# Reciprocals one expert earlier, v ahead of q, the decay through small transfers, the shared split behind q, and three of the first four token tiles normalised on VectorE

**Profiler page.** The page is one execution under the profiler, slowest core; times in us unless marked ns, Lnnn a source line. Parts: engine busy times, 40 slices in busy tenths (PEclk is TensorE's granted clock), DMA queues, the critical chain, the costliest instruction groups (busy, mean ns, idle before and its releaser), DMA issues.

```text
span 137.0 us, 2550 instructions
## 1 busy us (share of the span) xinstructions
PE 126.0 (92%) x830; PEld 108.0 (79%) x830; DVE 79.3 (58%) x159; ACT 54.3 (40%) x106; POOL 33.9 (25%) x57
## 2 busy tenths in 40 slices
PE   4978879999999998999999999999999899999940
PEld 1245446788888885999889899999999889999930
DVE  0777795794338999993635538374040404951763
ACT  4263888349696835325262222213131221600000
POOL 7603033023876000020201101201020010187730
PEclk9999999999999999999999999999999999999995
DMA  3664999999832101047794786988889366104672
GB/s 112 215 211 111 324 358 223 223 402 411 332 109 84 54 0 29 19 60 294 248 338 156 234 329 191 360 259 310 224 259 344 117 174 223 46 0 115 167 240 95
DMA packets 20052, 27.40 MB, mean 200 GB/s; under 512 B 1336, under 2 KB 16864, under 8 KB 20040
## 3 DMA queue, kind: packets, MB, share of 16 engines
q1 hardware_dynamic: 16232, 22.48, 51.9%
q0 software_dynamic: 1408, 3.58, 8.1%
q10 hardware_dynamic: 2400, 1.19, 2.9%
HBM read 19.90 MB, written 7.34 MB: 199 GB/s over the span
## 4 chain that ended last, share of the span: by engine, by line
PE 45%; DMA 28%; DVE 9%; issue 7%; POOL 6%; SPq 1%; DVEq 1%; ACT 1%; POOLq 0%
DMA sorted_rows<-yrow 15%; PE ps L1052 13%; PE ps L1068 7%; POOL q_sb L438 6%; DMA sgu<-_ffn_shared_gate_up_dram 4%; PE ps L291 4%; PE ps L289 4%; PE ps L290 4%; DMA wqkv<-in_L_attn_w_qkv_dram 3%; PE ps L918 3%; PE ps L931 3%; PE ps L924 3%; DMA q_sb<-sorted_rows,slot_row 3%; DMA x_sb<-in_L_attn_x_dram 2%; DVE yrow L793 2%
## 5 line engine op out<-in xcount | busy, mean ns | idle before, releaser
L1052 PE MATMUL ps<-xgT,gu 128*128 128x144 f32 x256 | 34.1, 286 | 0.7 <-DVE sgu L772 0.7
L1052 PEld LDWEIGHTS ps<-xgT,gu 128*128 128x128 f32 x256 | 32.5, 190 | 1.4 <-ACT xgT L513 1.1
L429 POOL DMA_DIRECT2D sorted_rows<-yrow x8 | 5.6, 701 | 61.3 <-DVE yrow L793 61.3
L801 DVE TENSOR_TENSOR wqkv<-rz,ps 128x288 f32<-128x288 f32 x16 | 7.2, 452 | 21.6 <-ACT rz L552 21.6
L1068 PE MATMUL ps<-wqkv,dn 128*128 128x144 f32 x128 | 17.7, 290 | 0.2 <-DVE wqkv L801 0.2
L1068 PEld LDWEIGHTS ps<-wqkv,dn 128*128 128x128 f32 x128 | 16.2, 190 | 0.4 <-DVE wqkv L801 0.4
L552 ACT ACTIVATE rz<-ps 128x288 f32<-128x288 f32 x16 | 6.6, 410 | 23.5 <-PE ps L1052 23.5
L289 PE MATMUL ps<-xT_hi,sgu_hi 128*128 128x512 f32 x32 | 12.8, 399 | 0.0
L290 PE MATMUL ps<-xT_lo,sgu_hi 128*128 128x512 f32 x32 | 12.5, 390 | 0.0
L291 PE MATMUL ps<-xT_hi,sgu_lo 128*128 128x512 f32 x32 | 12.5, 390 | 0.0
L793 DVE COPY yrow<-ps 72x512 f32<-72x512 f32 x9 | 6.2, 684 | 10.3 <-DMA sorted_rows<-yrow 10.3
(11 more groups left out here) (157 smaller groups left out, 228.9 us busy)
## 6 DMA issues: line engine op xcount, KB each, us to landing
gu<-in_L_ffn_w_gate_up_dram SPq DMA_DIRECT2D x8, 1024.0 KB, 6.6
dn<-in_L_ffn_w_down_dram SPq DMA_DIRECT2D x8, 512.0 KB, 6.9
sorted_rows<-zeros SPq DMA_DIRECT2D x1, 2592.0 KB, 16.8
sorted_rows<-yrow POOLq DMA_DIRECT2D x10, 144.0 KB, 5.3
wqkv<-sorted_rows SPq DMA_DIRECT2D x10, 144.0 KB
x_sb<-in_L_attn_x_dram SPq DMA_DIRECT2D x4, 256.0 KB, 2.9
sgu<-_ffn_shared_gate_up_dram SPq DMA_DIRECT2D x1, 1024.0 KB, 6.1
rden_rows<-rden ACTq DMA_DIRECT2D x1, 1024.0 KB, 11.9
```

What stands on the lines that cost most here:

```text
L801: V.tensor_tensor(hr[:, 2 * h:2 * h + 2, :].rearrange("p f s -> p (f s)"), act_sb[:, h, 0:2 * SLOTS], ps[:, 2 * h + 1, 0:2 * SLOTS], ALU.m ...
L1052: ins = mm(ps[:, 2 * h + u, (f % 2) * SLOTS:(f % 2 + 1) * SLOTS], gu[p][:, kc, col:col + P], xgT[:, kc, :], start=(kc == 0), stop=(kc == K ...
```

**Timings so far.**

| what | value |
|---|---|
| time, median of 3 executions | 139.45 us (138.6 to 140.13) |
| profiled execution, its own time | 138.81 us |
| span of its profile | 137.0 us |
| TensorE busy | 126.0 us, 92% of the span |
| VectorE / ScalarE / GpSimd busy | 79.3 / 54.3 / 33.9 us |
| chain that ended last | TensorE 45%, DMA 28%, VectorE 9%, issue 7%, GpSimd 6% |
| `rden_rows<-rden`, issue to landing | 11.9 us for 1024 KB |
| `ksum<-rden_rows` (the reciprocals read back), x2 | 4.8 us for 512 KB each |
| `gu` / `dn` refills, x8 each | 6.6 us for 1024 KB / 6.9 us for 512 KB |
| `sorted_rows<-yrow`, x10 | 5.3 us for 144 KB |
| last addition on VectorE | 134.44 us, 0.42 long |

**Reference program.**

```python
xn = layernorm(x)                                   # 1024 x 256
q, k, v = split(xn @ w_qkv)                         # 16 heads of 16
q, k = elu(q) + 1, elu(k) + 1
running_kv   = decay_scan(k * v, sigmoid(decay_param))   # s_t = decay * s_{t-1} + x_t, per head
running_ksum = decay_scan(k,     sigmoid(decay_param))
den  = clip(sum(q * running_ksum, per head), 1e-6)
attn = (q * running_kv / den) @ w_out

logits = xn @ router_w.T                            # 8 experts, the best one is taken
xs     = xn * sigmoid(best logit)
routed = (silu(xs @ gate_e) * (xs @ up_e)) @ down_e      # e: the token's expert, 256 -> 512 -> 256
shared = (silu(xn @ shared_gate) * (xn @ shared_up)) @ shared_down
out = x + attn + routed + shared
```

**Modification.** Seven things move. The order of the first loads: v's weights ahead of the second half of the tokens; v is rounded ahead of q. The decay parameter no longer goes through a matmul that spreads 16 heads over 256 channels: GpSimd's queue loads it, writes it 16 times over to DRAM, and loads it back as a 128x2 tile, and the sigmoid is taken there, its exponential behind the normalising of the second half. The split of the shared weights (rounding on ScalarE, the rest on VectorE) moves behind the second and fifth projection tile and behind the third q. The first shared tile comes after all projections. The reciprocals are written behind expert 4 instead of expert 5 and read back ahead of expert 6's rows. In the end the product with the reciprocals comes ahead of the last rows' copy. And of the first four token tiles VectorE normalises three (of the second four still two), the fourth of them being transposed second.

The diff, cut to its core:

```diff
+dec_rows = nc.dram_tensor("dec_rows", (D,), F32, kind="Internal").ap()
...
         x_load(1)
         w_load(1, s_wk)
...
+        w_load(2, s_wv)
         x_load(2)
         x_load(3)
-        w_load(2, s_wv)
         w_load(0, s_wq)
...
         for e in range(E - 2):
             refill(e)
-        rows_of(6)
...
         sp.wait_ge(s_rdram, 16)
...
             sp.dma_start(rspread[:, c, :].rearrange("p (i t) -> p i t", i=NT),
...
-        rows_of(7)
+        for e in range(E - 2, E):
+            rows_of(e)
...
+        pool.dma_start(dec_h[:, :], decay_param.rearrange("(h o) -> h o", o=1)).then_inc(s_dech, 16)
...
-        pool.memset(spread[:, :, :], 1.0).then_inc(s_const, 1)
...
-        pool.affine_select(out=spread[:, :, :], in_=spread[:, :, :], compare_op=ALU.is_ge, fill=0.0,
...
-        pool.affine_select(out=spread[:, :, :], in_=spread[:, :, :], compare_op=ALU.is_ge, fill=0.0,
...
+        pool.wait_ge(s_dech, 16)
+        pool.dma_start(dec_rows.rearrange("(h d o) -> h d o", d=HD, o=1), dec_h[:, :].unsqueeze(1).broadcast_to([HEADS, HD, 1])).then_inc(s_decr, 16)
...
+        pool.wait_ge(s_decr, 16)
+        for c in range(KC):
+            pool.dma_start(dec_in[:, c:c + 1], dec_rows[c * P:(c + 1) * P].rearrange("(p o) -> p o", o=1)).then_inc(s_dec, 16)
...
-        for h in range(2):
-            pool.wait_ge(s_shi, h + 1)
-            cols = slice(h * F, (h + 1) * F)
-            pool.tensor_tensor(sgu_lo[:, 1, cols], sgu[:, 1, cols], sgu_hi[:, 1, cols].bitcast(F32), ALU.subtract).then_inc(s_slo, 1)
...
         def norm(n):
             act.wait_ge(s_rstd, n + 1)
-            for i in (n * TH + 2, n * TH + 3):
+            for i in range(n * TH + (3, 2)[n], (n + 1) * TH):
...
         def x_hi(n):
...
-        act.dma_start(dec_in[:, :], decay_param.rearrange("(h o) -> h o", o=1)).then_inc(s_dec, 16)
         act.wait_ge(s_const, 1)
...
         act.wait_ge(s_var, 1)
...
         x_hi(0)
+        act.wait_ge(s_wv, 16)
+        A(wqkv_hi[:, :, 2 * D:3 * D], wqkv[:, :, 2 * D:3 * D], ACT.Copy).then_inc(s_whv, 1)
         act.wait_ge(s_wq, 16)
...
-        act.wait_ge(s_wv, 16)
-        A(wqkv_hi[:, :, 2 * D:3 * D], wqkv[:, :, 2 * D:3 * D], ACT.Copy).then_inc(s_whv, 1)
         act.wait_ge(s_var, 2)
...
-        act.wait_ge(s_dec, 16)
+        norm(1)
+        act.wait_ge(s_dec, 16 * KC)
         A(dec_e[:, :], dec_in[:, :], ACT.Exp, scale=-1.0).then_inc(s_dece, 1)
-        norm(1)
         x_hi(1)
-        act.wait_ge(s_sgu, 16)
-        for h in range(2):
-            A(sgu_hi[:, 1, h * F:(h + 1) * F], sgu[:, 1, h * F:(h + 1) * F], ACT.Copy).then_inc(s_shi, 1)
...
         def scale_tokens(tiles):
...
                     act.wait_ge(s_wlq, 1)
                     act.wait_ge(s_lrow, NH)
...
+                if t in (2, 5):
+                    c = t // 3
+                    act.wait_ge(s_sgu, 16)
+                    A(sgu_hi[:, c, :], sgu[:, c, :], ACT.Copy).then_inc(s_shi, 1)
...
                     act.wait_ge(s_top, 1)
...
         for k in range(LAST):
...
-                read_end((0, 1, 2, 3, 5, 7)[k])
+                read_end((0, 1, 2, 3, 4, 7)[k])
...
                 act.wait_ge(s_sdn, 16)
...
-        one_, two, three_, four, six, total = ends
+        one_, two, three_, four, five, total = ends
...
         def expert_tiles(begin, end):
...
         expert_tiles(three_, four)
         act.wait_ge(s_denst, 16)
...
-        expert_tiles(four, six)
+        expert_tiles(four, five)
         act.wait_ge(s_rden, 1)
         act.dma_start(rden_rows.rearrange("(q d) t -> q d t", d=HD), rden[:, :].unsqueeze(1).broadcast_to([NT * HEADS, HD, P])).then_inc(s_rdram, 16)
-        expert_tiles(six, total)
-        gate_silu(LAST)
-        hidden_hi(LAST)
-        for c in range(KC):
+        expert_tiles(five, total)
...
+        def attention_hi(c):
             act.wait_ge(s_att, c + 1)
             A(att_hi[:, c, :], kvsum[:, c, :], ACT.Copy).then_inc(s_atth, 1)
...
+        attention_hi(0)
+        gate_silu(LAST)
+        attention_hi(1)
+        hidden_hi(LAST)
...
     def _(dve):
...
-            for i in (n * TH, n * TH + 1):
+            for i in range(n * TH, n * TH + (3, 2)[n]):
...
         def x_lo(n):
...
-        dve.wait_ge(s_dece, 1)
-        link(V.tensor_scalar(dec_1[:, :], dec_e[:, :], 1.0, None, ALU.add))
-        V.reciprocal(dec_h[:, :], dec_1[:, :]).then_inc(s_dech, 1)
-        dve.wait_ge(s_sgu, 16)
-        V.tensor_copy(sgu_hi[:, 0, :], sgu[:, 0, :]).then_inc(s_sgh, 1)
-        dve.wait_ge(s_sgh, 1)
-        V.tensor_tensor(sgu_lo[:, 0, :], sgu[:, 0, :], sgu_hi[:, 0, :].bitcast(F32), ALU.subtract).then_inc(s_sgl, 1)
-        x_lo(1)
...
+        x_lo(1)
...
         def half(a):
...
-            if a == 0:
-                dve.wait_ge(s_decp, 1)
-                V.tensor_copy(decay[:, :], ps[:, 7, 64:64 + KC]).then_inc(s_decay, 1)
...
+            if a == KC:
+                for h in range(KC):
+                    dve.wait_ge(s_shi, h + 1)
+                    V.tensor_tensor(sgu_lo[:, h, :], sgu[:, h, :], sgu_hi[:, h, :].bitcast(F32), ALU.subtract).then_inc(s_slo, 1)
+                dve.wait_ge(s_dece, 1)
+                link(V.tensor_scalar(dec_1[:, :], dec_e[:, :], 1.0, None, ALU.add))
+                V.reciprocal(decay[:, :], dec_1[:, :]).then_inc(s_decay, 1)
...
         def k_scan(a):
...
-        dve.wait_ge(s_sgl, 1)
+        dve.wait_ge(s_slo, KC)
...
         for k in range(LAST):
...
-            if k < 6:
-                read_end((0, 1, 2, 3, 4, 7)[k])
+            read_end((0, 1, 2, 3, 4, 5, 7)[k])
...
-        one_, two, three_, four, five, total = ends
+        one_, two, three_, four, five, six, total = ends
...
         def expert_tiles(begin, end):
...
         V.reciprocal(rden[:, :], den[:, :]).then_inc(s_rden, 1)
...
-        expert_tiles(five, total)
-        rows_copy(total)
-        hidden(LAST)
+        expert_tiles(five, six)
         V.tensor_tensor(wout_lo, wout[:, :, :], wout_hi.bitcast(F32), ALU.subtract).then_inc(s_plo, 1)
+        expert_tiles(six, total)
         dve.wait_ge(s_spread, 16 * KC)
...
             V.tensor_tensor(kvsum[:, c, :], kvsum[:, c, :], rspread[:, c, :], ALU.mult).then_inc(s_att, 1)
-        hidden_lo(LAST)
+        rows_copy(total)
+        hidden(LAST)
...
+        hidden_lo(LAST)
...
         def transpose_tokens(n):
-            for j in range(TH):
+            for j in ((0, 3, 1, 2), (0, 1, 2, 3))[n]:
...
-                if j < 2:
-                    pe.wait_ge(s_xn, 2 * n + j + 1)
+                if j < (3, 2)[n]:
+                    pe.wait_ge(s_xn, 3 * n + j + 1)
...
-                    pe.wait_ge(s_xna, 2 * n + j - 1)
+                    pe.wait_ge(s_xna, (1, j)[n])
...
         def transpose_logits():
...
-            pe.wait_ge(s_decay, 1)
...
             for kc in range(KC):
...
-                    if kc == 0:
-                        pe.wait_ge(s_sgl, 1)
-                    else:
-                        pe.wait_ge(s_slo, u + 1)
+                    pe.wait_ge(s_slo, kc + 1)
...
         transpose_tokens(0)
         for t in range(3):
             qkv_tile(t)
+        router_logits(0)
         transpose_tokens(1)
-        router_logits(0)
         qkv_tile(3)
...
-        pe.wait_ge(s_dech, 1)
-        for c in range(KC):
-            ins = mm(ps[:, 7, 64 + c:65 + c], spread[:, c, :], dec_h[:, :], start=True, stop=True)
-        ins.then_inc(s_decp, 1)
         qkv_tile(4)
...
         qkv_tile(5)
         qkv_tile(6)
...
-        for t in range(7, 10):
-            qkv_tile(t)
-        for u in range(2):
-            shared_tile(0, u)
-        for t in range(10, 12):
+        for t in range(7, 12):
             qkv_tile(t)
...
-        for k in range(1, LAST):
+        for k in range(LAST):
```

More of the change, by code:

```diff
@@ L63, in build @@
         head_r = sb("head_r", [P, KC, HEADS], F32R)
-        spread = sb("spread", [HEADS, KC, P], F32)
         em = sb("em", [P, E], F32)
@@ L112, in build @@
         wout = sb("wout", [P, KC, D], F32)
-        dec_in = sb("dec_in", [HEADS, 1], F32)
-        dec_e = sb("dec_e", [HEADS, 1], F32)
-        dec_1 = sb("dec_1", [HEADS, 1], F32)
         dec_h = sb("dec_h", [HEADS, 1], F32)
+        dec_in = sb("dec_in", [P, KC], F32)
+        dec_e = sb("dec_e", [P, KC], F32)
+        dec_1 = sb("dec_1", [P, KC], F32)
         decay = sb("decay", [P, KC], F32)
@@ L180, in build @@
         s_router = sem("s_router")
+        s_decr = sem("s_decr")
         s_dec = sem("s_dec")
@@ L221, in build @@
         s_dech = sem("s_dech")
-        s_decp = sem("s_decp")
         s_decay = sem("s_decay")
@@ L245, in build @@
         s_attl = sem("s_attl")
-        s_sgh = sem("s_sgh")
-        s_sgl = sem("s_sgl")
         s_shi = sem("s_shi")
@@ L373, in _ @@
             pool.memset(ones[:, :], 1.0).then_inc(s_const, 1)
+            pool.dma_start(dec_h[:, :], decay_param.rearrange("(h o) -> h o", o=1)).then_inc(s_dech, 16)
             pool.memset(nothing[:, :], 0.0)
```

(17 more changed lines are left out.)

**Outcome.** New time over old: 1.014, so slower.

| | kernel before | changed kernel |
|---|---|---|
| median time | 138.78 us (10 executions) | 142.52 us (10 executions) |
| range | 137.43 to 140.71 | 139.89 to 146.36 |
| profiled execution | 138.81 us, span 137.0 | 143.03 us, span 141.2 |

The ratio is 1.014, with a 95% interval of 1.0077 to 1.0203: slower by 1 to 2%, where 136.4 us had been forecast. The changed kernel's executions differ more among themselves than those of before; the ratio leaves out the slow ones of both kernels, so it is smaller than that of the medians (1.027), and the profile shown is of a slow one.

The account below looks back on a forecast made before the run. TensorE works almost without gap from about 22 to 131 us, so gains come only at the ends: 139.45 - 2.0 (head) - 1.5 (tail) + 0.5 (middle) = 136.4 us, 134.2 to 138.9 in 8 cases of 10.

Parts of the forecast that it names:

- the 2.0 us that the head was to give: Head: without table load and weight split ahead, router's second product starts near 18.5, not 20.55; decay matmuls leave TensorE; 2.0 us gained.
- The 1.5 us from the tail: Tail: reciprocals written one expert earlier clear the last expert's store, about 2 us off the chain into the gathers; 1.5 taken.
- The 0.5 us that the middle was to cost: Middle: reciprocals' write meets last weight refills, sorted load queues behind their reads, banks wait on ScalarE and VectorE; 0.5 us lost.
- the third tile on VectorE brings the first product forward by some 0.5 us: Head: VectorE's third token tile starts the first product some 0.5 us earlier, already inside the head's 2.0 us.
- The strongest way to be slower: Late weights or load behind reads stall two expert tiles 3 us each, decay's transfers late by 1.5: 143.5 us; slower 0.07.

**Why the prediction was wrong.**

It forecast 136.4 us and faster; 142.5 us and slower was measured.

The main cause is the decay's way through DRAM. The change writes 256 elements of four bytes, 1 KB, while tokens and weights are loaded. The write took 8.3 us, and the 256 KB token loads beside it 9.3 us instead of 3.0. TensorE stood for 3.7 us and then ran some 6 us at a granted clock of 0.50 (1.2 GHz). With the write taken away alone, and the decay read straight into place, the kernel took 136.2 us, a ratio to the kernel before of 0.9835 instead of 1.014: the write cost some 4 us by the ratios and 6.3 by the medians. Adding the write alone to the kernel before, with nobody reading it, cost 4.3 us by the medians (138.9 to 143.2) and moved the first expert's matmul from 54.6 to 58.7 us. The rival, that the new order of the loads made the tokens late, fell: with the tokens ahead of v's weights again the kernel still took 141.2 us, and v's and q's weights were late in their place (9.1 us).

In the profiled executions the head (up to the first expert's matmul) grew by 3.2 us where a gain of 2.0 was forecast, the expert stage by 2.75 where 0.5 was, and the tail shrank by 1.8 where 1.5 was; together that is the 4.2 us by which the span grew.

Point by point:

- The step that failed is the 2.0 us that the head was to give. It counted what the decay's matmuls took off TensorE (0.5 us) and the waits that the reordering removes; what the new small transfers do to the loads beside them it put at nothing, without a reason. Measured, the first expert's matmul came at 57.8 us instead of 54.6. Without the write it came at 51.7: all other moves in the head are worth 2.9 us, and the write took 6.1 in this execution. The decay's lateness was a further cost in one trace (ScalarE waited 2.7 us), not the main one. Even without the write the gain came in part by another way: the router's second product started at 19.0 us, not near 18.5, since by the rows the table load for the decay's exponential had moved ahead of the tokens' high parts and still held them up by some 0.8 us. Of the 2.9 us, 1.5 are there at that product; the rest was gained behind it.
- The 1.5 us from the tail held. From the last expert's last matmul to the last addition's end the time fell from 23.7 to 21.9 us, 1.8, and it was 21.9 to 22.2 in every variant with the early reciprocals: the gathers end before TensorE does. The stores of expert rows landed in 3.5 us at the median instead of 5.3. That the earlier reciprocals did it, and not the product with them being put ahead of the last rows' copy, was not tried by itself.
- The 0.5 us that the middle was to cost had the right mechanism and too small a size. The expert stage grew by 2.75 us (56.5 to 59.3). SyncE waits in order for the reciprocals' write (13.2 us) before it issues the next sorted rows, and TensorE waited 2.9 us for sorted rows in two tiles, 2.1 of it for those. With that load put ahead of the wait, and the write of the decay gone, the stage took 56.8 us and the kernel 135.0; with the write gone but the load still behind the wait they took 58.9 and 136.2. With the load put ahead and the write kept, the stage took 57.8 and the kernel 140.8, a difference in time that the spread in the head hides.
- That the third tile on VectorE brings the first product forward by some 0.5 us was wrong, though it was not counted on its own: with the tile given back to ScalarE, and the two edits above in place, the kernel took 135.4 us against 135.0, a difference within the noise, and the product started no later (9.4 us against 9.9), since TensorE begins the transposes as its warm-up matmuls end.
- The strongest way to be slower named the late load behind the reciprocals and the decay's transfers late by 1.5 us, at 143.5 us, and slower had a chance of 0.07. It had the first mechanism right. The second it had as a delay of the decay itself, not of the loads beside it, and the two expert tiles waited 2.9 us together instead of 3 each: that 143.5 lies near the measured 142.5 is luck.

Two statements of the Trainium skill's page "DMA: Bandwidth & Descriptors" bear on this. Its specifications give 512 bytes as the smallest transfer for line rate, with a read-modify-write below; the traces agree in direction (1 KB in 8.3 us), but no run here varied the size of an element, and reads of four-byte elements did no such harm, so the mechanism inside the engines stays open. Its section "Issuing engines are not separate DMA queues" says that transfers of all issuing engines share the same 16 DMA engines; the traces agree, since GpSimd's write held back SyncE's loads.

What stays open: why executions with the write differ so much (139.9 to 146.4 us, against 135.2 to 136.7 without it), whether it is the size of the elements or the DRAM as the target that does the harm, and whether the same elements written later, when no load is awaited, would cost anything.

**What to carry to other kernels.**

Do not count a small transfer by its bytes alone: look at its number of elements, at whether it writes to DRAM, and at what is in flight beside it. Here 256 elements written cost some 4 us. A broadcast can come from the source's access pattern in the load itself, and 128 such reads for each column cost little here (4.8 us, with the tokens in 4.4). An engine that issues transfers in order is a queue too: before a wait is moved ahead of an issue, look at who needs what comes behind it. And before work is moved off an engine at the start, see whether its consumer is ready sooner.

**What was not expected of the hardware.**

- A 1 KB write in four-byte elements took 8.3 to 9.4 us in four traces, and 256 KB loads issued beside or behind it took 5.5 to 9.3 us at the median instead of 3.0 to 4.5. Token loads issued just ahead of it or with it, in the two kernels that load them before v's weights, still landed in 2.9 to 3.2 us. From 9 to 11 us the DMA engines of the changed kernel were busy for a share of 0.93 and moved 38 GB/s (before: 0.29 and 101 GB/s).
- The same number of four-byte elements read from DRAM into the partitions of a tile at about the same time took 4.6 to 5.0 us in three traces and left the loads beside it at 4.2 to 4.5 us. Where the reads came after the write, they took 2.7 to 7.1 us.
- A gap of 3.7 us on TensorE was followed in three traces by 5 to 6 us of its work at a granted clock of 0.50; after the gap of 2.1 us in the kernel with the load alone put ahead, the clock fell as well, for a shorter stretch.
